# A new order for VectorE's work, and routing weights fetched from sixteen copies

## What was changed

The DRAM scratch for the weights holds sixteen copies of the 16 rows. One store writes them all. A buffer of `cbc` is then filled by eight transfers of 16 partitions, each with 8 rows in one piece from the copy of the same number, where four transfers of 64 partitions read the same 4 rows for each partition. The two semaphores of a buffer become one, and `weigh(0)` waits for the whole buffer. In VectorE's step the order of the calls is new, and `split_rstd` runs one step later (at `RPART`, which is `RSTD - 1`).

```diff
+COPIES = 16
-    c_d = nc.dram_tensor("c_scratch", [2, 2 * NE, CH], F32, kind="Internal").ap()
+    c_d = nc.dram_tensor("c_scratch", [2, COPIES, 2 * NE, CH], F32, kind="Internal").ap()
...
-        c_got = [[sem(f"c_got{b}{q}") for q in range(2)] for b in range(2)]
+        c_got = [sem(f"c_got{b}") for b in range(2)]
...
-                wait(sp, c_got[b][0], 32 * nth)
+                wait(sp, c_got[b], 128 * nth)
                 passed(sp)
-                wait(sp, c_got[b][1], 32 * nth)
-                passed(sp)
-                sp.dma_start(c_d[b], stat[Q_ROW * QUAD:Q_ROW * QUAD + 2 * NE, (p.r + k + COMB) % 2, :]).then_inc(c_put[b], 16)
+                rows = stat[Q_ROW * QUAD:Q_ROW * QUAD + 2 * NE, (p.r + k + COMB) % 2, :]
+                sp.dma_start(c_d[b].rearrange("c r n -> r c n"),
+                             rows.unsqueeze(1).broadcast_to([2 * NE, COPIES, CH])).then_inc(c_put[b], 16)
...
-                rows_of = c_d[b].rearrange("(e q r) n -> e q (r n)", e=2, q=2)
-                for q in range(2):
+                copies = c_d[b].rearrange("c (e r) n -> e c (r n)", e=2)
+                for group in range(C // COPIES):
                     for e2 in range(2):
-                        sp.dma_start(cbc[e2 * C:(e2 + 1) * C, b, 2 * q:2 * q + 2, :, :].rearrange("p m i n -> p (m i n)"),
-                                     rows_of[e2, q:q + 1, :].broadcast_to([C, EP * CH])).then_inc(c_got[b][q], 16)
+                        first = e2 * C + group * COPIES
+                        sp.dma_start(cbc[first:first + COPIES, b, :, :, :].rearrange("p m i n -> p (m i n)"),
+                                     copies[e2]).then_inc(c_got[b], 16)
...
-                if m % 2 == 0:
-                    dve.wait_ge(c_got[b][m // 2], 32 * nth + 32)
+                if m == 0:
+                    dve.wait_ge(c_got[b], 128 * nth + 128)
...
                     def rstd_step(n):
-                        on(tau, j, RSTD, lambda p, k: split_rstd(p, k, n))
-
+                        on(tau, j, RPART, lambda p, k: split_rstd(p, k, n))
+
+                    second_half(1)
+                    rstd_step(1)
+                    second_half(2)
+                    rstd_step(2)
+                    second_half(3)
+                    rstd_step(3)
+                    second_half(4)
+                    rstd_step(4)
+                    second_half(5)
                     on(tau, j, NORM, normed)
-                    second_half(1, 2, 3, 4, 5, 6)
+                    second_half(6, 7, 8, 9, 10, 11)
                     weighed(0)
-                    second_half(7, 8)
                     weighed(1)
                     if boxed:
                         take_box(tau + BOX_AHEAD)
+                    on(tau, j, DONE, result)
                     on(tau, j, RSTD, take_variance)
-                    second_half(9)
+                    first_half(1)
                     on(tau, j, RSTD, halve)
+                    first_half(2)
+                    on(tau, j, RSTD, first_guess)
+                    first_half(3)
                     on(tau, j, MAG - 1, take_magnitude)
-                    second_half(10)
-                    on(tau, j, RSTD, first_guess)
-                    first_half(1)
-                    second_half(11)
-                    first_half(2)
-                    on(tau, j, DONE, result)
                     box_step(1)
-                    first_half(3)
+                    first_half(4)
                     box_step(2)
-                    first_half(4)
+                    first_half(5)
+                    box_step(3)
+                    first_half(6)
+                    box_step(4)
+                    first_half(7, 8)
                     on(tau, j, CONV, gate)
-                    box_step(3)
-                    first_half(5)
                     weighed(2)
-                    box_step(4)
-                    first_half(6)
-                    rstd_step(1)
                     weighed(3)
-                    first_half(7)
-                    rstd_step(2)
-                    first_half(8)
-                    rstd_step(3)
-                    rstd_step(4)
```

## What the kernel has to compute

```python
xn = batchnorm(layernorm_over_channels(x)); m = mean(abs(xn), channels)
y = conv3x3(sign(xn), sign(W)) + b
x = x + relu(y * conv3x3(m, box) * alpha)

t = x as (image, pixel, channel);  n = layernorm(t)
probs = softmax(n @ router_w.T);  combine = top-2 of probs, normed to 1, else 0
out = n
for e in range(8):
    h = gelu(n @ w1[e] + b1[e])
    out = out + combine[:, e] * (h @ w2[e] + b2[e])
x = t + out
```

## The kernel as it stood

| | before |
|---|---|
| median of three runs | 1777.69 us (1776.04 to 1778.87) |
| profiled execution | 1777.2 us, span 1775.4 us |
| TensorE busy | 1561.9 us, 88% |
| VectorE busy | 1410.3 us, 79% |
| ScalarE busy | 1037.0 us, 58% |
| GpSimd busy | 671.8 us, 38% |
| DMA queue of the loads and stores | 364.61 MB, 81.8% of 16 engines' span |

### Its profile

How to read it: one execution, slowest core, us unless ns; L and a number is a source line. 1 busy time by engine, 2 the same in 40 slices (tenths; PEclk the granted TensorE clock), 3 DMA queues, 4 the chain that set the end, 5 groups by cost and what they waited for, 6 DMA issues and landing times.

```text
span 1775.4 us, 41229 instructions
## 1 busy us (share of the span) xinstructions
PE 1561.9 (88%) x9461; PEld 584.7 (33%) x9461; DVE 1410.3 (79%) x4535; ACT 1037.0 (58%) x1663; POOL 671.8 (38%) x2180
## 2 busy tenths in 40 slices
PE   6999848699998898998988998998898989999897
PEld 2333313233333332333333333333333333333232
DVE  3888832688888888788878887888788888888884
ACT  4666636466666665565655665666566666555453
POOL 2444403534443434334334343343343434344310
PEclk8999958799999999999999999999999999999999
DMA  5888645589998998898879898898889899888777
GB/s 165 258 254 257 212 141 162 126 196 234 221 235 210 223 215 219 193 221 220 217 194 223 214 224 198 213 228 210 206 212 222 214 225 222 196 189 186 176 185 171
DMA packets 161164, 367.84 MB, mean 207 GB/s; under 512 B 29328, under 2 KB 132096, under 8 KB 160928
## 3 DMA queue, kind: packets, MB, share of 16 engines
q1 hardware_dynamic: 159904, 364.61, 81.8%
q10 hardware_dynamic: 1024, 0.61, 0.1%
HBM read 283.92 MB, written 54.59 MB: 191 GB/s over the span
## 4 chain that ended last, share of the span: by engine, by line
issue 26%; POOL 25%; DVE 25%; PE 15%; DMA 3%; POOLq 2%; SPq 2%; DVEq 1%; ACT 1%; ACTq 0%
DVE hs L1192 7%; POOL x1t L1398 6%; POOL rtz L1347 5%; POOL rtz L1346 5%; POOL rtz L1345 4%; POOL rt L1348 4%; PE bank L773 4%; PE z L759 4%; PE bank L686 2%; POOLq L1342 2%; DMA c_scratch<-stat 2%; DVE u L1182 2%; PE bank L532 1%; PE z L525 1%; POOL prt L1348 1%
## 5 line engine op out<-in xcount | busy, mean ns | idle before, releaser
L759 PE MATMUL z<-u,w1s 64*128 64x448 f32 x1792 | 436.4, 587 | 101.7 <-DVE hs L1192 101.0
L1192 DVE TENSOR_TENSOR hs<-z,cbc 128x896 f32<-128x896 f32 x448 | 486.9, 1088 | 28.4 <-DMA cbc<-c_scratch 10.9
L919 ACT ACTIVATE z<-z,b1s 128x896 f32<-128x896 f32 x448 | 420.7, 974 | 61.7 <-PE z L759 61.4
L773 PE MATMUL bank<-hs,w2s 128*64 128x448 f32 x1792 | 406.0, 554 | 0.0
L1384 POOL COPY cs<-cs 112x192 bf16<-112x192 bf16 x112 | 39.2, 350 | 717.9 <-DVE cs L1272 717.9
L759 PEld LDWEIGHTS z<-u,w1s 64*128 64x128 f32 x1792 | 147.7, 189 | 331.2 <-DVE hs L1192 222.1
L899 ACT ACTIVATE stat<-bank 128x448 f32<-128x448 f32 x109 | 59.3, 544 | 189.6 <-PE bank L525 189.6
L773 PEld LDWEIGHTS bank<-hs,w2s 128*64 128x64 f32 x1792 | 107.7, 136 | 157.8 <-issue 130.9
L686 PE MATMUL bank<-xs,cw_pass 128*64 128x448 bf16 x1344 | 151.6, 361 | 0.0
L1392 POOL TENSOR_TENSOR x1t<-yr,xin 128x448 f32<-128x448 f32 x112 | 126.7, 1131 | 48.4 <-POOL rt L1348 35.3
L1137 DVE CAST cs<-rt 112x8 bf16<-112x8 f32 x112 | 21.9, 196 | 140.1 <-POOLq L1349 140.1
(11 more groups left out here) (147 smaller groups left out, 2753.3 us busy)
## 6 DMA issues: line engine op xcount, KB each, us to landing
cbc<-c_scratch SPq DMA_DIRECT2D x448, 448.0 KB, 7.3
xin<-in_x_dram SPq DMA_DIRECT2D x168, 224.0 KB, 7.9
xs<-sg SPq DMA_DIRECT2D x448, 58.0 KB, 4.0
v_scratch<-x1t SPq DMA_DIRECT2D x112, 224.0 KB, 2.8
vt<-v_scratch SPq DMA_DIRECT2D x112, 224.0 KB, 8.0
out_dram<-ob SPq DMA_DIRECT2D x112, 224.0 KB, 5.9
xs<-in_x_dram SPq DMA_DIRECT2D x56, 224.0 KB, 3.3
c_scratch<-stat SPq DMA_DIRECT2D x112, 28.0 KB, 8.4
```

The costliest lines, as they stand in the source:

```text
L759: pe.matmul(bank[2 * (m % 2) + i][:, :CH], w1s[rows, m * 128:(m + 1) * 128], u[rows, k, :], start=True, stop=True).then_inc(z_ps, 1)
L773: mm = pe.matmul(rows[i], w2s[:, m, :], hs[:, m, i, :], start=False, stop=(m == EP - 1))
L919: nc.scalar.activation(hidden, hidden, ACT.Gelu, bias=b1s[:, m:m + 1]).then_inc(h_done, 1)
L1192: nc.vector.tensor_tensor(hs[:, m, :, :], z[:, 2 * (m % 2):2 * (m % 2) + 2, 0:CH], cbc[:, b, m, :, :], ALU.mult).then_inc(s_done, 1)
```

## On the chip

Change in run time: +30.0%.

The changed kernel takes 2311.74 us (2300.78 to 2317.35) against 1776.87 us: a ratio of 1.3001, with an interval of 1.2951 to 1.3051. The profiled execution took 2300.78 us, its span is 2299.0 us. I had forecast 1703 us.

The account below looks back on a forecast made before the run. TensorE was to set the pace: at most 91 us of its waits return, less some 15 us for layer-1 waits, leaving 75 us: 1778 - 75 = 1703 us, range 1650 to 1860, if the fetch ran faster than 224 GB/s.

Parts of the forecast that it names:

- the 1.25 us a step: Main loop, VectorE's wait before splitting GpSimd's Newton result: 137.9 us in 110 waits, expected to vanish with the new order.
- TensorE then sets the pace: Main loop: with VectorE's wait gone, TensorE was to bound the step, so at most its 91 us come back.
- 75 us: Whole kernel: expected gain, at most 91 us of TensorE's waits less some 15 us for third and fourth layer-1 products.
- My bound: TensorE's wait for the last weighting, 91.4 us in 97 waits: at most this was to come back.
- The step that failed: Weight fetch: expected to rise from 224 to 327 GB/s, each queue no longer reading the same row, and take 5.6 us.
- The other side that I named: Weight fetch: rate hangs on partitions reached; at half of 224 GB/s 16.8 us, kernel near 2700 us; slower in all 0.36.
- 1.3 us a step for the sixteenfold store: Store of the weights each step: sixteen copies add 430 KB of writing, 1.3 us at 327 GB/s.
- 12.5 us for all transfers: All transfers of a step with the fetch still at 224 GB/s: 8.4, 2.8 and 1.3 us, over the 11.9 us wanted.

## Looking back

### Why the prediction was wrong

**The main cause.** The changed kernel takes 2311.74 us, where the kernel before took 1776.87 us, because each transfer that fetches the routing weights writes only 16 neighbouring partitions. With every fourth partition in their place, and copies, bytes and number of transfers the same, it took 1927.16 us; with one stored copy the same move went from 2363.73 to 1638.44 us. Over all its packets the fetch ran at 223 GB/s before the change, at 144 GB/s to neighbours and at 267 GB/s to every fourth partition. At 144 GB/s its 1.835 MB and the 1.38 MB of other transfers, at 321 GB/s, fill the DMA engines for some 17.1 us of each step. A step of the changed kernel took 17.3 us on average, one of the kernel before 12.9 us. That the places of the partitions are the cause is shown by these two pairs of runs; by what means they act is not.

**What the order of VectorE's calls brings was forecast well in size, but not in what sets the pace.** I said that the 1.25 us a step in which VectorE waits for GpSimd's Newton result vanish, that TensorE then sets the pace, and that 75 us come back. With the new order alone and the old transfers the kernel took 1697.34 us, 80 us less than the 1777.67 us of the kernel before; the wait fell from 137.9 to 12.4 us and TensorE's wait for weightings from 91.4 to 26.4 us. TensorE does not set the pace there: the chain that ended last is 45% DMA and 15% TensorE, VectorE waits 43.8 us for fetched weights, and the DMA engines are 94% busy. So 80 us beside my 75 is in part luck. My bound, that at most the 91 us of that one wait come back, was too low as well: with the new order, one stored copy and a fetch to every fourth partition, TensorE does set the pace (69% of the chain), and the kernel took 1638.44 us, 139 us less than before. TensorE's idle time fell by 107 us and its busy time by 31 us. In the changed kernel this gain can't show, for the old order with the new transfers takes 2297.54 us: the DMA engines are full, so an earlier weighting only waits longer.

**The step that failed is the rate of the fetch.** I held that it would rise from 224 to 327 GB/s since each queue no longer reads the same row. That took the source for the limit. It fell to 144 GB/s, and with one copy and every fourth partition it ran at 270 GB/s, so one row read by all queues is no limit at those rates. The rows before the change could not choose: the fetch at 224 GB/s differed from the other transfers at 327 GB/s both in its source, one row for many partitions, and in its reach, 64 partitions where most of the others write or read 128.

**The other side that I named, that the rate hangs on the partitions, is what happened, but at another size.** I put it at half of 224 GB/s and some 2700 us. With one stored copy it came nearest, 131 GB/s over all packets and 118 in the slowest stretch read, and the kernel took 2364 us: two fetches lie 18.1 us apart in that trace (1012.84 and 1030.96 us), not 21 us. With the copies it is 144 GB/s. I gave that side and all others together 0.36, and a range that ended at 1860 us, too little for a sum that needed a rate which no row showed for such a transfer.

By the Trainium skill (SBUF — State Buffer, "Door 1: The DMA port swizzle") a transfer's rate follows how many of 16 ports its partitions reach: 64 partitions of one half reach eight, 16 neighbours four, and by its formula every fourth partition of a half reaches eight again. The traces agree that neighbours are the slow case, 131 to 144 GB/s against 223 for 64 partitions and 267 to 270 for every fourth. Its ceilings for a single transfer, 218 GB/s at eight ports and 109 at four, are passed here, where several transfers are in the queues at once.

**The store was sized in DMA time alone.** I took 1.3 us a step for the sixteenfold store, and 12.5 us for all transfers with the fetch as it was. With the sixteen copies stored and the old fetch of 64 partitions a step did take 12.5 us on average; the store cost 58 us in all over the new order alone, 0.5 us a step. Beside the fast fetch in eight transfers it cost 289 us, 2.6 us a step: there SyncE's queue is the chain (64%), and the issue of the `vt` load, the second behind the store, takes a median of 3.66 us in place of 0.34 us. What holds that issue wasn't tried. It takes 0.34 us beside the fetch in four transfers, and 0.36 us in the changed kernel, which has the same store and the same eight transfers to neighbours, so the store and the eight issues do not hold it by themselves.

**What stays open:** why sixteen copies raise the fetch to neighbouring partitions from 131 to 144 GB/s. The queues may read faster from different copies or only drift apart and crowd less; no run tells these apart. Open too is why eight transfers to every fourth partition run faster than four of 64 partitions; their packets are twice as long, which no run tried alone. Nor does the number of partitions alone set a rate: the four 58 KB transfers of a step write 64 partitions each too, and in the trace before their packets of 928 bytes took 49 ns on average, 301 GB/s on 16 engines.

### What to carry to other kernels

When a transfer is cut into smaller ones, look first at which partitions each of them writes: keep a small transfer spread (here every fourth partition) and not packed, for 16 neighbours cost 385 us that a slice with a step gave back. Before copies are stored for a faster read, change only the places of the destination, or only the source, in one run: a row of the trace before in which both differ cannot say which is the limit. A gain that shortens a step also needs the DMA time of the new step to fit in it, so a reordering and a new transfer scheme are best timed apart: here the order alone saved 80 us, and beside the new transfers nothing of it could be seen.

### What the runs showed of the hardware that I had not expected

- Eight transfers of 16 spread partitions, in packets twice as long, fetch faster, 267 to 270 GB/s over all packets, than four of 64 partitions at 223 GB/s, and the kernel with them is 59 us faster than the new order alone (1638.44 against 1697.34 us).
- An issue on SyncE's queue is not a fixed cost: the same `vt` load took a median of 0.34 us in one kernel and 3.66 us in another, and there the queue itself became most of the chain (64%).
- TensorE's granted clock fell with the waits: the run's mean is 0.862 after against 0.963 before, a mix of 2.4 GHz and 1.2 GHz, and one fetch stretch shows 0.82 behind a stretch in which TensorE worked 1.08 of 4 us. The layer-1 products took 714 ns on average where they took 587. I read that as a result of the slow fetch and not its cause, since the DMA engines are 99% busy between 400 and 2100 us.
